# A mixed attention and fast-feedforward layer: the second linear bias as one 128-row pass, the leaf mask formed first, the norm's tiles in three bank pairs

**Profile.** How to read it: one execution, slowest core, us unless ns; L and a number is a source line. 1 busy time by engine, 2 the same in 40 slices (tenths; PEclk the granted TensorE clock), 3 DMA queues, 4 the chain that set the end, 5 groups by cost and what they waited for, 6 DMA issues and landing times.

```text
span 806.0 us, 12163 instructions
## 1 busy us (share of the span) xinstructions
PE 766.9 (95%) x4766; PEld 726.0 (90%) x4766; DVE 487.9 (61%) x934; ACT 381.0 (47%) x655; POOL 182.1 (23%) x137
## 2 busy tenths in 40 slices
PE   0899999999999999999999999988999999999998
PEld 0888999998999999999999999877998998999996
DVE  6468874785775677567676776675543454352532
ACT  3453565564655556586867552343333333321420
POOL 6352332322322230260404485000000000000000
PEclk9999999999999999999999999999999999999999
DMA  5222222322223323212121632312332223231202
GB/s 191 104 85 102 69 89 105 106 104 65 94 106 105 105 65 122 106 52 106 53 105 53 235 105 94 135 53 105 118 140 108 105 105 104 105 132 33 98 1 78
DMA packets 14389, 79.59 MB, mean 99 GB/s; under 512 B 3216, under 2 KB 3504, under 8 KB 5616
## 3 DMA queue, kind: packets, MB, share of 16 engines
q1 hardware_dynamic: 11088, 74.45, 25.7%
q0 software_dynamic: 2960, 4.26, 1.6%
q10 hardware_dynamic: 288, 0.14, 0.1%
HBM read 76.66 MB, written 2.19 MB: 98 GB/s over the span
## 4 chain that ended last, share of the span: by engine, by line
PE 81%; DVE 10%; ACT 7%; issue 1%; DMA 1%; DVEq 0%; ACTq 0%
PE g_bank L1391 44%; PE g_bank L1418 13%; PE o_bank L1473 4%; PE t_bank L1462 3%; PE s_bank L1761 2%; DVE w_lo L847 2%; ACT w_hi L489 2%; PE s_bank L1450 2%; PE s_bank L1451 2%; PE s_bank L1349 2%; PE g_bank L1349 2%; ACT q_st L526 1%; PE t_bank L1761 1%; ACT q_st L524 1%; PE g_bank L1850 1%
## 5 line engine op out<-in xcount | busy, mean ns | idle before, releaser
L1391 PE MATMUL g_bank<-act_hi,w_hi 128*128 128x384 f32 x632 | 220.3, 349 | 0.1
L1391 PE MATMUL g_bank<-act_hi,w_lo 128*128 128x384 f32 x632 | 212.0, 335 | 0.0
L1391 PE MATMUL g_bank<-act_lo,w_hi 128*128 128x384 f32 x632 | 211.5, 335 | 0.0
L847 DVE TENSOR_TENSOR w_lo<-raw,w_hi 128x2048 fp32r<-128x2048 f32 x58 | 136.2, 2349 | 36.6 <-ACT w_hi L489 36.0
L489 ACT ACTIVATE w_hi<-raw 128x2048 fp32r<-128x2048 f32 x67 | 127.9, 1908 | 25.0 <-PE s_bank L1761 12.5
L1391 PEld LDWEIGHTS g_bank<-act_hi,w_hi 128*128 128x128 f32 x632 | 119.0, 188 | 3.6 <-issue 3.4
L1391 PEld LDWEIGHTS g_bank<-act_lo,w_hi 128*128 128x128 f32 x632 | 118.9, 188 | 0.0
L1391 PEld LDWEIGHTS g_bank<-act_hi,w_lo 128*128 128x128 f32 x632 | 118.6, 188 | 0.0
L415 POOL DMA_INDIRECT edge_table<-ew,eidx x51 | 69.7, 1366 | 156.5 <-DMA edge_table<-ew,eidx 153.3
L364 POOL TENSOR_TENSOR w_lo<-raw,w_hi 128x2048 fp32r<-128x2048 f32 x10 | 45.9, 4589 | 106.4 <-ACT w_hi L489 106.3
L989 DVE TENSOR_TENSOR pT_lo<-t_bank,pT_hi 128x384 fp32r<-128x384 f32 x96 | 50.4, 551 | 26.2 <-ACT pT_hi L583 25.5
(11 more groups left out here) (252 smaller groups left out, 1570.7 us busy)
## 6 DMA issues: line engine op xcount, KB each, us to landing
raw<-wstream_dram SPq DMA_DIRECT2D x68, 1024.0 KB, 4.8
x_sb<-x_dram SPq DMA_DIRECT2D x3, 512.0 KB, 5.2
y_acc<-x_dram POOLq DMA_DIRECT2D x3, 512.0 KB, 5.3
out_dram<-out_sb SPq DMA_DIRECT2D x6, 256.0 KB, 2.0
edge_table<-ew,eidx POOLq DMA_INDIRECT x51, 2.2
edge_table<-mask POOLq DMA_DIRECT2D x1, 576.0 KB, 4.3
mask<-edge_table POOLq DMA_DIRECT2D x1, 576.0 KB, 4.3
bo_b<-bo_dram POOLq DMA_DIRECT2D x1, 512.0 KB, 7.1
```

What stands on the lines that cost most here:

```text
L847: V.tensor_tensor(flat(w_lo[s][:, :, :]), raw[:, s, :], flat(w_hi[s][:, :, :]), ALU.subtract) \
L1391: last = mm(out, w2[a], x2[b], start=k == 0 and a + b == 0, stop=not after and k == KT - 1 and a == 1)
```

**Starting point.**

| what | value |
|---|---|
| median of 3 runs | 807.25 us (807.08 to 808.85) |
| the profiled execution | 807.75 us, span 806.0 us |
| TensorE matmuls (PE) | busy 766.9 us, 95% of the span |
| VectorE (DVE) | busy 487.9 us, 61% |
| ScalarE (ACT) | busy 381.0 us, 47% |
| GpSimd (POOL) | busy 182.1 us, 23% |
| the chain that ended last | 81% of the span on PE, 10% on DVE, 7% on ACT |

**Task.**

```python
xn = _layernorm(x, axis=-1)
x = x + gnn_attention(xn, mask_of_edges) + mix_attention(xn)
xn = _layernorm(x, axis=-1)

def _fff(x, node_w, node_b, w1, b1, w2, b2):        # 16 leaves, 64 hidden units in each
    ...                                             # four routing decisions give each row its leaf
    sel = jax.nn.one_hot(leaf, N_LEAVES, dtype=xf.dtype)
    hidden_all = jax.nn.relu(jnp.einsum('nd,ldh->lnh', xf, w1) + b1[:, None, :])
    hidden = hidden_all * sel.T[:, :, None]
    return jnp.einsum('lnh,lho->no', hidden, w2) + sel @ b2

q, k, v = (_fff(xn, *weights[f]) for f in "qkv")
x = x + softmax(q @ k.T / sqrt(1024)) @ v
```

**Change tried.** The low half of `b2` is written to partitions 32 to 47 of the tile that holds the high half in partitions 0 to 15. The other partitions are zeroed once by GpSimd. The transposed selection is copied to the same two places, so that one matmul over 128 rows adds both halves. VectorE forms `nsel` straight from PSUM, and the two copies of the selection follow after the first linear layer. The three tiles of a norm go to three pairs of banks. At the start, GpSimd's copy of the first weight unit waits until the norm's statistics are through, VectorE takes over the subtraction of that unit, and the unit's first tile runs in three rounds: high by high, high by low, low by high.

```diff
-ON_POOL = (U_K0, U_A0, mix_v(0), ...)
+ON_POOL = (U_A0, mix_v(0), ...)
-("b2_hi0", [LEAVES, MB], F32R), ("b2_lo0", [LEAVES, MB], F32R), ... ("selT", [LEAVES, N], F32R),
+("b2_st0", [P, MB], F32R), ("b2_st1", [P, MB], F32R), ("selT", [P, N], F32R),
+        top, low16 = slice(0, LEAVES), slice(32, 32 + LEAVES)
+        ln_bank = [g_bank, s_bank[1:3], t_bank]
...
 # GpSimd
             pool.wait_ge(raw_in[0], 16)
+            pool.wait_ge(ln_v, 2 * NT)
             nc.gpsimd.tensor_copy(flat(w_hi[0][:, :, :]), raw[:, 0, :]).then_inc(w_hi_ready, 1)
-            split_lo(U_K0)
             split_lo(U_A0)
...
+            pool.wait_ge(s_full, S_FFN0)
+            for a in (b2_st0, b2_st1, selT):
+                nc.gpsimd.memset(a[:, :].bitcast(F32), 0.0).then_inc(bias_zeroed, 1)
...
 # ScalarE
             take_norm(0, 0)
-            norm(x_sb, 0, 2)
-            take_norm(0, 1)
+            root(0, 2)
+            take_norm(0, 1, (0,))
+            scaled(x_sb, 0, 2)
+            take_norm(0, 1, (1,))
             take_norm(0, 2)
...
+            act.wait_ge(bias_zeroed, 3)
             for f in range(3):
-                act.wait_ge(o_full, PV_SEL + f + 1)
-                nc.scalar.activation(selT[:, :], o_bank[0:LEAVES, 0:N], ACT.Copy).then_inc(selT_ready, 1)
                 ...                                  # the first linear layer
+                act.wait_ge(nsel_ready, f + 1)
+                for r in (top, low16):
+                    nc.scalar.activation(selT[r, :], o_bank[top, 0:N], ACT.Copy).then_inc(selT_ready, 1)
...
 # VectorE
                 norm(x_sb, 0, t, (0, 1))
+            take_norm(0, 0)
             ...                                      # four small operations for the edge keys
+            take_norm(0, 1)
             ...
-            for t in range(NT):
-                take_norm(0, t)
+            take_norm(0, 2)
+            split_lo(Index(U_K0))
...
-                V.tensor_tensor(b2_lo[s][:, :], b2_raw[f][:, cols], b2_hi[s][:, :], ALU.subtract)
+                V.tensor_tensor(b2_st[s][low16, :], b2_raw[f][:, cols], b2_st[s][top, :], ALU.subtract)
-                dve.wait_ge(selT_ready, f + 1)
+                dve.wait_ge(o_full, PV_SEL + f + 1)
                 V.tensor_scalar(nsel[0:LEAVES, :], o_bank[0:LEAVES, 0:N], -1.0, 1.0, ALU.mult, ALU.add)
...
 # TensorE
                     if hi_first and m == 0:
                         for k in range(KT):
-                            for b in (src_hi, src_lo):
-                                mm(out, w_hi[s][:, k, c], b[:, k0 + k, :], ...)
+                            if k % 4 == 0:
+                                pe.wait_ge(g_hi, 2 * NT - 1 + k // 4)
+                            mm(out, w_hi[s][:, k, c], src_hi[:, k0 + k, :], start=k == 0, stop=False)
+                        taken(fill_of(n))
+                        for k in range(KT):
+                            mm(out, w_hi[s][:, k, c], src_lo[:, k0 + k, :], start=False, stop=False)
...
-                    pe.wait_ge(g_free, fill0 + 2 * t + j + 1)
+                    if t == 0:
+                        pe.wait_ge(g_free, fill0 + j + 1)
-                        last = nc.tensor.transpose(g_bank[j][...], nat[:, t, k * P:(k + 1) * P], ident[:, :])
+                        last = nc.tensor.transpose(ln_bank[t][j][...], nat[:, t, k * P:(k + 1) * P], ident[:, :])
...
-                            mm(out, b2_hi[s][:, c], selT[:, :], start=False, stop=False)
-                            return mm(out, b2_lo[s][:, c], selT[:, :], start=False, stop=True)
+                            return mm(out, b2_st[s][:, m * P:(m + 1) * P], selT[:, :], start=False, stop=True)
...
-                    mm(out, selT[:, c], b2_hi[u % 2][:, :], start=False, stop=False)
-                    return mm(out, selT[:, c], b2_lo[u % 2][:, :], start=False, stop=True)
+                    return mm(out, selT[:, t * P:(t + 1) * P], b2_st[u % 2][:, :], start=False, stop=True)
```

More of the change, by code:

```diff
@@ L67, in chain_unit @@
     return U_A0 if u == 0 else mix_v((u - 1) // 3) + (1, 2, 4)[(u - 1) % 3] if u < 10 else mix_v(3) + u - 9
-ON_POOL = (U_K0, U_A0, mix_v(0), U_GNN + 4, U_GNN + 5, U_GNN + 7, U_GNN + 8, U_GNN + 10, U_GNN + 11, U_OUT + 1)
+ON_POOL = (U_A0, mix_v(0), U_GNN + 4, U_GNN + 5, U_GNN + 7, U_GNN + 8, U_GNN + 10, U_GNN + 11, U_OUT + 1)
 def lo_turn(n):
@@ L248, in program @@
                  ("vf_lo", [P, NT, D], F32R)])
-        (q_st, q_lo, k_st, v_st), (h_lo, b2_hi0, b2_lo0, b2_hi1, b2_lo1, selT, pf_ring) = region(
+        (q_st, q_lo, k_st, v_st), (h_lo, b2_st0, b2_st1, selT, pf_ring) = region(
                 "region_heads", 24,
@@ L252, in program @@
                  ("v_st", [P, NT, HG, 2, DH], F32R)],
-                [("h_lo", act3, F32R), ("b2_hi0", [LEAVES, MB], F32R), ("b2_lo0", [LEAVES, MB], F32R),
-                 ("b2_hi1", [LEAVES, MB], F32R), ("b2_lo1", [LEAVES, MB], F32R), ("selT", [LEAVES, N], F32R),
+                [("h_lo", act3, F32R), ("b2_st0", [P, MB], F32R), ("b2_st1", [P, MB], F32R), ("selT", [P, N], F32R),
                  ("pf_ring", [P, NT, N], F32)])
-        b2_hi, b2_lo = [b2_hi0, b2_hi1], [b2_lo0, b2_lo1]
+        b2_st = [b2_st0, b2_st1]
+        top, low16 = slice(0, LEAVES), slice(32, 32 + LEAVES)
         v_hi, v_lo = v_st[:, :, :, 0, :], v_st[:, :, :, 1, :]
@@ L323, in program @@
         leaf_ready = sem("leaf_ready")
-        selT_ready = sem("selT_ready")
+        selT_ready, bias_zeroed, nsel_ready = sem("selT_ready"), sem("bias_zeroed"), sem("nsel_ready")
         b2_hi_ready, b2_ready = sem("b2_hi_ready"), sem("b2_ready")
@@ L544, in take_N, with take_norm, root, scaled @@
                                      ACT.Copy).then_inc(g_hi, 1)
-            def take_norm(fill0, t):
-                for j in range(2):
+            def take_norm(fill0, t, halves=(0, 1)):
+                for j in halves:
                     act.wait_ge(g_full, fill0 + 2 * t + j + 1)
                     nc.scalar.activation(act_hi[:, 4 * j:4 * j + 4, t * P:(t + 1) * P],
-                                         g_bank[j][:, :].rearrange("p (k n) -> p k n", n=P),
+                                         ln_bank[t][j][:, :].rearrange("p (k n) -> p k n", n=P),
                                          ACT.Copy).then_inc(g_hi, 1)
-            def norm(src, n, t):
+            def root(n, t):
                 act.wait_ge(ln_v, 2 * (NT * n + t) + 1)
                 nc.scalar.activation(rstd[:, t:t + 1], nmr[:, t:t + 1], ACT.Sqrt).then_inc(ln_root, 1)
+            def scaled(src, n, t):
                 act.wait_ge(ln_v, 2 * (NT * n + t) + 2)
@@ L559, in norm @@
                                      scale=rstd[:, t:t + 1]).then_inc(ln_a, 1)
+            def norm(src, n, t):
+                root(n, t)
+                scaled(src, n, t)
             def exps(kind, g, h, tiles=range(NT)):
@@ L789, in second_bias @@
                 s = n.slot(2)
-                nc.scalar.activation(b2_hi[s][:, :], b2_raw[f][:, cols], ACT.Copy).then_inc(b2_hi_ready, 1)
+                nc.scalar.activation(b2_st[s][top, :], b2_raw[f][:, cols], ACT.Copy).then_inc(b2_hi_ready, 1)
             def last_bias(u):
@@ L934, in take_norm @@
                     at = act_lo[:, 4 * j:4 * j + 4, t * P:(t + 1) * P]
-                    V.tensor_tensor(at, g_bank[j][:, :].rearrange("p (k n) -> p k n", n=P),
+                    V.tensor_tensor(at, ln_bank[t][j][:, :].rearrange("p (k n) -> p k n", n=P),
                                     act_hi[:, 4 * j:4 * j + 4, t * P:(t + 1) * P], ALU.subtract).then_inc(g_free, 1)
@@ L1281, in second_bias @@
                 dve.wait_ge(b2_hi_ready, k.value(1, 1))
-                V.tensor_tensor(b2_lo[s][:, :], b2_raw[f][:, cols], b2_hi[s][:, :], ALU.subtract).then_inc(b2_ready, 1)
+                V.tensor_tensor(b2_st[s][low16, :], b2_raw[f][:, cols], b2_st[s][top, :], ALU.subtract) \
+                 .then_inc(b2_ready, 1)
             def last_bias(u):
@@ L1288, in _ @@
             for f in range(3):
-                dve.wait_ge(selT_ready, f + 1)
+                dve.wait_ge(o_full, PV_SEL + f + 1)
                 V.tensor_scalar(nsel[0:LEAVES, :], o_bank[0:LEAVES, 0:N], -1.0, 1.0, ALU.mult, ALU.add) \
-                 .then_inc(o_free, 1)
+                 .then_inc(nsel_ready, 1)
                 with dve.Fori(0, 2) as it:
@@ L1371, in gemm_T @@
                         unit_ready(n)
-                    pe.wait_ge(g_free, f.value(1, 1))
+                    pe.wait_ge(g_free, LN_FILLS - 4 + 2 if m == 0 and hi_first else f.value(1, 1))
                     out, c = g_bank[m][:, 0:N], slice(m * P, (m + 1) * P)
@@ L1375, in gemm_T @@
                         for k in range(KT):
-                            for b in (src_hi, src_lo):
-                                mm(out, w_hi[s][:, k, c], b[:, k0 + k, :], start=k == 0 and b is src_hi, stop=False)
+                            if k % 4 == 0:
[4 more added lines that the diff above has]
```

(29 more changed lines are left out.)

**Predicted.** The prediction took TensorE, busy for 95% of the span, to bound the kernel. Its terms 9 + 9.3 + 6 + 0.5, about 25 us, gave 782.5 us, range 779 to 787; faster 0.96.

**After the run.** The kernel now needs 3.2% less time.

The changed kernel takes 781.62 us (median; 780.38 to 783.47) against 808.05 us (807.08 to 809.69) for the kernel before: a ratio of 0.9676, 95% interval 0.9663 to 0.9689, so 26.4 us less. The two profiled executions span 806.0 and 778.6 us. The profiled one of the changed kernel is its fastest; its other runs have spans of 779.8 to 781.7 us at a mean granted clock of 0.998 to 0.996 instead of 1.000, so stages are compared by the profiled executions and totals by medians.

What follows compares the result with a forecast made beforehand.

Steps and rivals of the forecast that it cites:

- 9.3 + 6 us: Second linear layer's bias: one 128-row pass saves 0.58 us on each of 16 feature-major tiles, 0.5 on each of twelve row-major.
- The start: Before the first real matmul: norm no longer held up by GpSimd, bank pairs, high halves first; matmul near 17.5 us, minus 9.
- something would be eaten: At the start: the weight split was expected to take back some of the gain, leaving minus 9 us.
- The mask: Forming the mask before the selection copy takes that copy, 0.5 us, out of one exposed wait.
- The second norm: It stays bound by VectorE's order, so the change gains nothing there.
- The way to slower: Stacked pass still pays the shape's price and VectorE's 2.3 us split, colliding with GpSimd's, delays first units: about 809 us; slower 0.02.

**Why the prediction was right, and where a term was off.**

**The main cause.** The second linear layer's bias gave about 15 of the 26 us, because its 16-row passes no longer interrupt a stream of 128-row matmuls. The number of passes is the smaller part of it. With the two 16-row passes put back alone the kernel took 797.58 us instead of 781.62. With two passes that both cover 128 rows it took 785.73. With the single pass cut to 48 rows, which hold everything that is not zero, it took 792.21: each feature-major tile then pays about 0.20 us more in the pass (0.37 instead of 0.17) and 0.20 us more in the 24 matmuls behind it (4.36 instead of 4.16); in the row-major tiles it is 0.19 and 0.18. So leaving the 128-row shape and coming back, 28 times, costs some 11 us, and 28 second passes cost 4. The kernel before already held a control: its mask pass in the first linear layer covers 128 rows, all but 16 of them zero (in bf16), and takes 0.18 us with 4.17 us behind it. The prediction had read exactly this from the chain, where 24 identical matmuls took 4.38 us behind a 16-row pass and 4.17 us elsewhere, and its 9.3 + 6 us is what the traces show (15.3 us tile by tile, 15.4 us over the stretch).

The Trainium skill's page "TensorEngine Tiling (Array Packing)" states under Key Properties that changing the tiling mode drains TensorE, and under Available Configurations it lists modes of 128, 64 and 32 rows. The trace agrees: 16 and 48 rows cost the same 0.37 us and the same slow start of what follows, 128 rows neither. That a drain is what happens inside is the Trainium skill's statement and is not shown here; the runs show the price.

**The start: right mechanism, a term too small.** The prediction took 9 us from the start: 5.4 for the collision of GpSimd's copy and subtraction of the first weight unit with VectorE's norm, 3.8 for bank pairs and rounds together, less 0.2 eaten by the weight split. The start gave 11.1 us, 0.6 of which is an input transfer that happened to land sooner. The collision was right: with GpSimd's part of the start as before, the one-column operation lasted 4.36 us again and the kernel took 788.23 us, and a matmul group at some 39 us that all these kernels have, the score row of the first head group, came 5.26 us later. The rounds (2.3 us at that group, 784.08 us for the kernel without them) and the bank pairs (3.0 us, 784.99 us for the kernel with one pair) were undersized. These are losses when one part alone is undone; ahead of that group the parts overlap, so they are not shares of the gain. Two things were missed. The first matmul came at 16.68 us and not near 17.5. And the first tile also ran faster: from its first matmul to the next tile's 5.42 us instead of 7.56, because fewer of its matmuls followed each other at 0.32 us and more at 0.17.

The step that something would be eaten was right in kind and too small: the prediction left 0.2 us for it, and TensorE waits 0.79 us at 27.3 us. VectorE's new weight split holds up GpSimd's next subtraction, that subtraction holds up a four-column VectorE operation, which lasted 3.49 us, and what TensorE needs comes after it. The collision was moved to a place where it costs less, not removed.

The page "SBUF — State Buffer" of the Trainium skill, under Who interferes with whom, states that a VectorE instruction with two SBUF inputs contends with a GpSimd instruction that reads SBUF, that one in a two-port mode, which tensor_scalar can enter, contends with GpSimd as well, and that whoever issues first blocks the other for the whole instruction. The trace agrees in both directions: the one-column operation with two SBUF inputs ended with GpSimd's (19.29 and 19.28 us), the four-column one likewise (25.01 and 24.98), GpSimd's subtraction, recorded from 19.53 while VectorE's own split ran until 20.52, took 5.45 us instead of 4.49, and operations that read PSUM ran at their usual 0.35 us beside it.

**The number: in part luck.** The median lies 0.9 us from the forecast, closer than the steps. Between the two profiled executions the gain is 27.4 us against a sum of 24.8: the start gave 11.1 instead of 9, the bias 15.4 instead of 15.3, the mask 1.0 instead of 0.5. The median of the changed kernel lies 1.2 us above its profiled execution, which brings it back to the forecast.

**The mask: half of its worth.** The prediction took out the selection copy, 0.5 us. TensorE's wait for the mask fell from 1.28 to 0.71 us, and the next unit's first tile no longer starts 0.30 us late behind VectorE: nearly 1 us by the two chains. This was not tried by itself, so the cause is read from the traces and not shown.

**The second norm: nothing, as said.** The distance between the two kernels is the same before and after it, 11.06 and 11.04 us. The stretch from the last projection tile to the leaf transposes takes 32.13 us with one bank pair (the kernel before) and 32.15 with three; VectorE's work on one tile after the other stands on its chain in both.

**The way to slower did not come.** The stacked pass pays 0.17 us and no price of the shape. VectorE's new split of 2.28 us is done at 20.52 us, and TensorE's weight load for the round that needs it waits only 0.17 us for it. Its collision with GpSimd's next subtraction did come, and cost TensorE the 0.79 us above.

**What to carry to other kernels.**

Look at the chain for a group of identical matmuls that takes longer behind one kind of instruction than elsewhere; a short pass amid full ones costs as much in the matmuls behind it as in its own line, and here zero rows that keep the shape were cheaper than a short operand. A tiny VectorE operation that takes microseconds is not slow but held up: look for what ends at the same instant on GpSimd. When it is moved, look again for the next pair that meets.

**What the runs showed of the hardware that I had not expected.**

- 48 rows cost as much as 16: 0.37 us for the pass of 384 columns and 4.36 us for the 24 matmuls behind it, against 0.17 and 4.16 us with 128 rows.
- TensorE's first matmuls follow each other at 0.32 us. With 384 columns that is 1.2 columns per ns, the pace of the lower of the clock's two levels (1.2 and 2.4 GHz), while the granted-clock column reads 1.00 in the same stretch; that the clock is the cause is read from the pace alone. In the kernel before, with bursts of transposes at 9.38, 20.75 and 23.34 us, that pitch lasts from 26.70 to 32.8 us. In the changed kernel, with bursts at 8.77, 11.62 and 14.79 us, the pitch is 0.17 from 18.7 us on, 2 us after the first matmul. Part of what the change brings at the start is that TensorE gets to the faster pitch sooner: from the first matmul to the next tile it takes 5.42 us, but 6.98 with the rounds undone, 6.46 with one bank pair and 6.44 with GpSimd's start as before.
- How long VectorE's four-column operation takes depends on how much of GpSimd's subtraction is left. It lasted 3.49 us in the changed kernel, 1.53 with GpSimd's start as before, 1.85 with one bank pair and 0.87 with the rounds undone, and ended each time 0.02 to 0.03 us after that subtraction (25.01 and 24.98, 29.41 and 29.39, 27.80 and 27.77, 24.90 and 24.87 us).
- Runs of one kernel differ by 1 to 3 us, and in the traces that difference lies at the second norm. The stretch from the last projection tile to the leaf transposes takes 32.13 to 32.15 us in the four executions with a mean granted clock of 1.000 (the kernel before, the changed one, the one with 48 rows, the one without rounds), 33.25 to 33.52 in the three at 0.997 or 0.998, and 34.41 in the one at 0.996. In the execution with GpSimd's start as before TensorE stands idle for 2.14 us there, waiting for VectorE, and a microsecond after it resumes the granted clock falls to 0.50, its level of 1.2 GHz, from about 538 to 541 us. In the changed kernel the same wait takes 2.15 us and the clock stays at 1.00, so what decides it is open.
